# Cumulative decay logarithms of a recurrence group made by one restarting scan and one subtraction

## The diff under test

One scan over the 512 columns of a group, whose first operand is 0 at the first column of every block of 8 and 1 elsewhere, gives the running sums of each block. One subtraction of column 3, broadcast over the block, gives `ex`. The scan is issued where the first column instruction stood, the subtraction two comparisons later; the other column instructions, `lg` and the write into `p8` are gone, and ScalarE reads columns 3 and 7 of the running sums for `gm` and `p8`. The wait on `p16_ready` moves from VectorE to ScalarE. GpSimd sets the new constant tile at the start in place of clearing `ex`.

```diff
-                for t in (ex, mt, gx, bt, wx, qx):
+                for t in (mt, gx, bt, wx, qx):
                     own(pool.memset(t[:], 0.0))
+                own(pool.memset(restarts[:], 1.0))
+                own(pool.memset(rows(restarts[:])[:, :, 0:1], 0.0))
...
-                        act.activation(gm[:], lg[:], ACT.Exp, scale=-1.0).then_inc(q["exps"], 1)
-                        act.activation(p8[:, g % 3, :], p8[:, g % 3, :], ACT.Exp, scale=-1.0).then_inc(q["exps"], 1)
+                        act.activation(gm[:], rows(run_sums[:])[:, :, 3], ACT.Exp).then_inc(q["exps"], 1)
+                        if g >= 3:
+                            act.wait_ge(q["p16_ready"], g - 2)
+                        act.activation(p8[:, g % 3, :], rows(run_sums[:])[:, :, 7], ACT.Exp).then_inc(q["exps"], 1)
...
                         dve.wait_ge(q["gated"], 2 * g + 2)
                         if g >= 1:
                             dve.wait_ge(q["exps"], 4 * g)
-                        own(dve.tensor_scalar(exr[:, :, 2], alr[:, :, 3], -1.0, None, ALU.mult))
-                    elif u == 34:
-                        dve.wait_ge(q["gated"], 2 * g + 2)
-                        if g >= 1:
-                            dve.wait_ge(q["exps"], 4 * g)
-                        own(dve.tensor_copy(exr[:, :, 4], alr[:, :, 4]))
-                    elif u in (18, 19):
-                        k = u - 17
-                        own(dve.tensor_tensor(exr[:, :, 2 - k], exr[:, :, 3 - k], alr[:, :, 3 - k], ALU.subtract))
-                    elif u in (35, 36):
-                        k = u - 34
-                        own(dve.tensor_tensor(exr[:, :, 4 + k], exr[:, :, 3 + k], alr[:, :, 4 + k], ALU.add))
-                    elif u == 20:
-                        own(dve.tensor_tensor(lg[:], exr[:, :, 0], alr[:, :, 0], ALU.subtract))
-                    elif u == 37:
-                        own(dve.tensor_tensor(exr[:, :, 7], exr[:, :, 6], alr[:, :, 7], ALU.add))
+                        own(dve.tensor_tensor_scan(run_sums[:], restarts[:], al[:], 0.0, ALU.mult, ALU.add))
                     elif u == 38:
-                        if g >= 3:
-                            dve.wait_ge(q["p16_ready"], g - 2)
-                        dve.tensor_tensor(p8[:, g % 3, :], lg[:], exr[:, :, 7], ALU.subtract)\
-                           .then_inc(q["ex_ready"], 1)
+                        dve.tensor_tensor(exr, rows(run_sums[:]), rows(run_sums[:])[:, :, 3:4].broadcast_to([P, STEPS * M, C]),
+                                          ALU.subtract).then_inc(q["ex_ready"], 1)
...
-                    run(elements, p + 2, 34)
                     run(follow, p + 3, 17)
                     run(compare, p + 3, 18)
                     run(follow, p + 3, 18)
-                    run(elements, p + 2, 18)
                     run(later, p + 4, 0)
-                    run(elements, p + 2, 35)
+                    run(elements, p + 2, 38)
                     run(spikes, p + 3, 0)
```

More of the change, by code:

```diff
@@ L430, in recurrence @@
         kd, qc = full("kd"), full("qc")
+        run_sums, restarts = full("running_sums"), full("restarts")
         qn, spa = full("qn"), full("spikes_in_alpha")
@@ L442, in recurrence @@
         r0 = sb("resets", [P, 2, HQ])
-        lg = sb("lg", [P, STEPS * M])
         gm = sb("gm", [P, STEPS * M])
@@ L1384, in _ @@
                 dve.memset(aus[R:R + 1, :], 1.0).then_inc(q["cleared"], 1)
-                exr, alr = rows(ex[:]), rows(al[:])
+                exr = rows(ex[:])
                 def bound(g, b, j):
@@ L1676, in _ @@
                     run(compare, p + 3, 19)
-                    run(elements, p + 2, 19)
                     run(later, p + 4, 1)
-                    run(elements, p + 2, 36)
                     run(follow, p + 3, 19)
                     run(state, p, 21)
-                    run(elements, p + 2, 20)
                     run(later, p + 4, 2)
                     run(compare, p + 3, 20)
-                    run(elements, p + 2, 37)
                     run(follow, p + 3, 20)
-                    run(elements, p + 2, 38)
                     run(spikes, p + 3, 1)
```

## The program it belongs to

```python
def step(carry, ins):
    s, mem = carry
    qt, kt, vt, dt, at, bt = ins
    mem = DECAY * mem + dt
    sg = sigmoid(SBETA * (mem - THR))
    hard = (mem > THR)
    spike = sg + stop_gradient(hard - sg)
    mem = mem - spike * THR
    alpha = sigmoid(at + asp * spike)
    ...
    s = s * alpha[..., None]
    pred = einsum('bhk,bhkv->bhv', kt, s)
    s = s + (beta * kt)[..., None] * (vt - pred)[:, :, None, :]
    out = einsum('bhk,bhkv->bhv', qt, s)
```

## Baseline

| | |
|---|---|
| time, median of 3 (lowest to highest) | 1504.81 us (1503.25 to 1522.0) |
| span of the profiled execution (core 6, the slowest) | 1504.3 us |
| spans of the other cores in it | 1492.3 to 1501.7 us |
| granted TensorE clock, core 6 | 0.862 |
| busy in the whole span | PE 79%, DVE 78%, ACT 58%, POOL 48% |
| first and last run of L1544, the first decay instruction | 123.0 us, 689.9 us |

### Its profile

The page is one execution under the profiler, slowest core; times in us unless marked ns, Lnnn a source line. Parts: engine busy times, 40 slices in busy tenths (PEclk is TensorE's granted clock), DMA queues, the critical chain, the costliest instruction groups (busy, mean ns, idle before and its releaser), DMA issues. The chain is left out here.

```text
span 1504.3 us, 54277 instructions; the slowest of 8 cores (1492.3 to 1504.3 us)
## 1 busy us (share of the span) xinstructions
PE 1193.0 (79%) x22822; PEld 880.8 (59%) x22822; DVE 1170.8 (78%) x3011; ACT 868.2 (58%) x1817; POOL 716.9 (48%) x687
## 2 busy tenths in 40 slices
PE   4045788888888898988875788888888888898875
PEld 2024666666666677766642466666566566665663
DVE  4668898999889898874225899998799888898871
ACT  4135665555556566664323467777677666776662
POOL 0225676666667776667212444443443444344420
PEclk9556787887878888988767899999999999999995
DMA  2300000000000000000023011131131131211010
GB/s 55 63 0 2 3 4 4 3 4 3 4 3 4 3 4 4 5 4 4 4 78 104 11 29 30 30 104 29 29 103 30 29 104 29 82 50 29 18 41 8
DMA packets 23364, 43.18 MB, mean 29 GB/s; under 512 B 4849, under 2 KB 15537, under 8 KB 22354
## 3 DMA queue, kind: packets, MB, share of 16 engines
q1 hardware_dynamic: 23122, 39.71, 9.0%
HBM read 22.27 MB, written 0.26 MB: 15 GB/s over the span
## 5 line engine op out<-in xcount | busy, mean ns | idle before, releaser
L2063 PE MATMUL ps<-layer_wqkv,xs 128*128 128x512 f32 x392 | 191.7, 617 | 20.9 <-DVE k_parts L2347 6.7
L1460 DVE TENSOR_TENSOR_SCAN ps<-small_consts,ps 128x64 f32<-128x64 f32 x512 | 149.9, 293 | 22.9 <-DVE rc_resets L1414 0.9
L547 POOL TENSOR_TENSOR rc_state_decayed<-rc_state,rc_p 128x256 f32<-128x256 f32 x128 | 92.5, 723 | 88.8 <-DVE rc_state L1475 87.6
L2047 POOL TENSOR_TENSOR pr<-pr,rs 128x1024 f32<-128x1024 f32 x32 | 60.8, 1902 | 133.8 <-DVE rs L2417 133.8
L2063 PEld LDWEIGHTS ps<-layer_wqkv,xs 128*128 128x128 f32 x392 | 70.5, 196 | 87.9 <-issue 86.5
L1447 DVE TENSOR_TENSOR ps<-rc_thresholds,ps 128x60 f32<-128x60 f32 x512 | 112.8, 220 | 10.5
L2258 ACT ACTIVATE pt<-ps 64x512 f32<-64x512 f32 x128 | 75.5, 590 | 58.0 <-PE ps L2126 55.7
L2037 POOL TENSOR_TENSOR qr<-qr,q_parts 128x1024 f32<-128x1024 f32 x32 | 76.6, 2394 | 52.3 <-DVE q_parts L2347 52.3
L2041 POOL TENSOR_TENSOR kr<-kr,k_parts 128x1024 f32<-128x1024 f32 x33 | 77.7, 2355 | 47.9 <-DVE k_parts L2347 47.4
L2114 PE MATMUL ps<-kt,qt 128*64 128x64 f32 x2048 | 69.7, 228 | 29.4 <-DVE qt L2409 15.1
L2210 ACT ACTIVATE squares<-ps 128x1024 f32<-128x1024 f32 x65 | 66.5, 1023 | 41.5 <-PE ps L2063 40.4
(11 more groups left out here) (321 smaller groups left out, 3496.1 us busy)
## 6 DMA issues: line engine op xcount, KB each, us to landing
vs<-vs SPq DMA_DIRECT2D x33, 384.0 KB, 3.5
layer_wqkv<-in_wqkv SPq DMA_DIRECT2D x6, 1536.0 KB, 8.2
vs<-vs SPq DMA_DIRECT2D x32, 128.0 KB, 3.4
layer_wo_pairs<-in_wo SPq DMA_DIRECT2D x6, 512.0 KB, 8.2
layer_w<-in_w SPq DMA_DIRECT2D x6, 341.0 KB, 7.3
layer_w<-in_w SPq DMA_DIRECT2D x6, 192.0 KB, 6.7
x_stream<-in_x SPq DMA_DIRECT2D x4, 256.0 KB, 5.8
gate_wff<-in_L_attn_Wff SPq DMA_DIRECT2D x3, 256.0 KB, 4.5
```

The costliest lines, as they stand in the source:

```text
L547: return pool.tensor_tensor(out, x, y, ALU.mult)
L1460: dve.tensor_tensor_scan(links[:, to:to + SCAN], s.ratios, links[:, link(k):link(k) + SCAN], 0.0, ALU.mult, ALU.add).then_inc(q["resets"], 1)
L2063: ins = pe.matmul(ps[:, bank0 + m, :], xs[:, j % 2, HALO:HALO + TILE], wqkv[:, l % 2, col + 512 * m:col + 512 * m + 512], start=True, stop ...
```

## On the chip

The kernel now needs 1.4% more time.

| | before | after |
|---|---|---|
| time, median (lowest to highest) | 1504.81 us (1499.34 to 1522.0) | 1535.52 us (1521.44 to 1555.45) |
| ratio of the times | | 1.0145, 95% interval 1.0111 to 1.018 |
| span of the profiled execution, slowest core | 1504.3 us | 1521.3 us |
| median span of the eight cores in it | 1498.4 us | 1516.3 us |

The change made the kernel slower by 1.45%, about 22 us. The ratio leaves out executions in which one die ran at a lower clock than the other, which the median after has among them; so the ratio is the number to use, and 1504.81 x 1.0145 is 1526.6 us.

What follows compares the result with a forecast made beforehand. VectorE's queue was taken as the bound. Saving 3.3 us less 2.1 us new cost gives 1.2 us a group, 19 us in 16 groups; about 3 us lost and some 3 us gained leave 19 us less: 1486 us, range 1475 to 1499.

Steps and rivals of the forecast that it cites:

- VectorE's queue sets the length of a period, and what leaves it shortens the period nearly one for one: Between 300 and 450 us: VectorE's queue sets a period of about 37 us; removed work shortens 16 periods nearly one for one.
- The subtraction takes 0.7 us: VectorE, each group: the new 512-column subtraction should take about 0.7 us, since 448 columns take 0.65.
- TensorE's nearness and short dependent gaps take back 3 us: Over the whole kernel: TensorE, not far behind VectorE, and short dependent gaps left unfilled cost about 3 us of the saving.
- The scan takes 1.2 us: VectorE, each group: the new 512-column scan costs 1.2 us, taking each column at about twice 1 ns.
- GpSimd's hindrance, 0.2 us: At the new VectorE work of each group: GpSimd may hold up a long operation on SBUF operands; 0.2 us added.
- The exponentials of the last group start 3 us earlier, a gain: Last group: its exponentials, which nobody overlaps, start some 3 us earlier, counted as a gain.
- The way to the other side: the long scan and GpSimd hold each other up, 1 us more each, 1517 us: Every group: both new instructions cost 1 us more than alone, 0.8 us more a group; near 1517 us, no separate chance.

## Looking back

### Why the prediction was wrong

It forecast 1486 us, 19 us less, within 1475 to 1499 us. Measured was 1.45% more, about 1527 us by the ratio.

**The main cause.** The scan was put where VectorE owes the state chain its next link, and there it takes 2.2 us: 1.22 us of its own and 0.99 us of waiting for a GpSimd multiplication that had started just before. TensorE, which needs VectorE's masked copy (`rc_ux`) to go on, idles 2.4 us a group behind it in the median, where it idled 1.5, often goes on at half clock, and brings the chain's next product late. The chain of state updates grew by 14.0 us, and in it VectorE is busy no longer than before (475 us against 474) but idle 12 us more. With the restart pattern in PSUM, so that the scan never waits for GpSimd, the kernel took 1.0013 times the time of before instead of 1.0145; the same three short scans with the pattern left in SBUF, which still wait, took 1.0209 times. A second part, 6.4 us, is in the fill, the stretch before the first state update, and there it is VectorE's own time: the sums are ready sooner, so the exponentials and GpSimd's multiplications start earlier and fall onto VectorE's spike steps. With the subtraction alone put back to its late place the kernel took 1.0072 times the time of before. That brought back the fill wholly and 5.7 us of the chain. The two do not add: either alone, taken away, gives back half or more.

Point by point:

- *VectorE's queue sets the length of a period, and what leaves it shortens the period nearly one for one.* This is the step that failed. It was read from a busy time of 135 of 150 us. What set the period was a chain that goes to and fro between VectorE and TensorE, with both over 85% busy. With 1.3 us of VectorE's work taken out of each group and `rc_ux` left at its place (pattern in PSUM), the time did not fall, and a period of the pipeline became 0.24 us shorter. With no work added, but three column instructions moved ahead of `rc_ux`, it rose by 1.58%: `rc_ux` was 1.1 us later in most groups and over 2 us in the last ones. With the same instructions as the change and the scan behind the state addition, it fell by 1.17%.
- *The subtraction takes 0.7 us.* Right: 0.68.
- *TensorE's nearness and short dependent gaps take back 3 us.* This is the only place where the sum had the chain, and it was far too small: the chain cost 14.0 us.
- *The scan takes 1.2 us.* Right for a scan that is alone: 1.22 us for 512 columns against 0.293 us for 64, so 2.06 ns a column ((1.217 - 0.293) / 448), where plain operations have 0.94 ns ((0.684 - 0.262) / 448). (At one column per ns the scan would come to 0.7 us, 0.293 + 0.448, and not to the 0.6 of the prediction, which did not use it.) The Trainium skill, DVE: opcode table, instruction layouts, handler registers and perf-mode slots, section 6 (Datapath and trigger behaviour), says that the built-in `tensor_tensor_scan` runs at half throughput; the trace agrees.
- *GpSimd's hindrance, 0.2 us.* The mis-sized term: 0.99 us at the scan in nearly every group, and 4.4 us more in the fill on instructions that the change never touched. The rows had shown it: the first column instruction took 1.21 us in the median and 0.37 at the least, at this very place. The prediction took the 1.21 us for that instruction's own cost and counted it as saved, where most of it was the wait for GpSimd, and the scan inherited the wait.
- *The exponentials of the last group start 3 us earlier, a gain.* In the last group they start 6.2 us behind its first decay instruction, and 6.6 before, so 0.4 us earlier and not 3; what follows the chain became 2.3 us shorter. The prediction did not ask what early exponentials do in the first groups: there they started 2.3 us earlier, and that was a loss, not a gain (fill +6.4 us, and gone with the subtraction put back late). In the chain they started only 0.4 us earlier.
- *The way to the other side: the long scan and GpSimd hold each other up, 1 us more each, 1517 us.* (1 us more each than alone is 0.6 us more a group; the 0.8 has the 0.2 for GpSimd in it a second time.) The nearest to what happened, and right about the scan; but the subtraction was not hindered (0.68 us), and what the hold-up costs came through TensorE and not through VectorE's time. It was thought of and given far too little weight.

The Trainium skill, SBUF — State Buffer, section Who interferes with whom, states that a VectorE instruction with two SBUF inputs contends with a GpSimd instruction that reads SBUF, that one with at most one SBUF input does not, outside the 2-port perf modes, and that issue order decides which of the two blocks. For the scan the traces agree: 2.2 us with both operands in SBUF against three times 0.48 us with one in PSUM, and GpSimd's decay behind the scan at 1.53 us instead of 0.61. The first column instruction of the kernel before, a `tensor_scalar` with a single SBUF input, took 1.21 us beside GpSimd's multiplication and 0.37 us at the least; the same section lists `tensor_scalar` among the operations that can enter a 2-port mode, and no run here shows in which mode it ran.

What stays open: how much of the hold-up is the lower TensorE clock and how much is only the later start; no run held the clock up. Moving `rc_ux` alone ahead of the scan did not help (1.0174): the state addition then stood behind the scan, and TensorE idled up to 3.3 us for that. In that kernel the next `rc_ux` was in time again (8.46 us, 8.57 before), and the one behind it 1.5 us late, with TensorE at a mean clock of 0.61 instead of 0.94 in between; this speaks for the clock, but GpSimd's multiplications had moved as well. Open too is what gave back 5.7 us of the chain when the subtraction was issued later: the state addition, which no longer stood behind it, or the later exponentials.

### What to carry to other kernels

Before an engine's busy time is taken for the bound, look for a chain that passes between two busy engines in turn, and ask of every long instruction which link of it will stand behind it; the place for it is right behind the link that hands the turn to the other engine (here 2.6% between two places for the same two instructions, which also changed what GpSimd hindered). An instruction whose median is three times its minimum is waiting for something: find out what before its time is counted as saved, as whatever stands there next may inherit the wait. And a result that is ready earlier moves another engine's work: see what that will fall onto.

### What the runs showed of the hardware

- Short VectorE instructions with two SBUF operands, issued while GpSimd has one multiplication after another to do, took turns with it: five in a row took 1.13 to 1.20 us each instead of 0.27 or 0.35 us, one for nearly every GpSimd instruction of 1.2 to 1.4 us.
- Reading the scan's pattern from PSUM cost 0.1 us at most: three scans of 168 to 176 columns in 1.32 us together, one of 512 from SBUF, unhindered, in 1.22 us.
- TensorE's granted clock fell to 0.52 (the 1.2 GHz level) behind an idle time of 2.83 us and stayed at 1.00 behind one of 1.50 us, in the two groups shown; four matmuls took 1.11 us and 0.66 us. Idle times of at most 2.2 us, in the kernel before, came ahead of a mean clock under 0.75 in 43 of 112 groups.
